# Vision tower on eight cores: undivided rows into the layer norms, a centred projection weight, the residual added by TensorE, C kept in PSUM

## The chip, the cores and the metric

One Trainium2 chip, all 8 cores, one launch. The metric is the device time of the slowest core in microseconds. TensorE is named PE in the profile, VectorE DVE, ScalarE ACT, GpSimd POOL, SyncE SP.

## The reference

```python
# tokens: 64 images, 64 patches of 768 values, a weight of its own for every patch n
q, k, v = (einsum('bnf,nfd->bnd', flat, W) + b for W, b in qkv)      # d = 192
scores = einsum('bnd,cnd->nbc', q, k) / sqrt(192)                    # over the images, per patch
attn = einsum('nbc,cnd->bnd', softmax(scores), v)
ln = (attn - mean) / sqrt(var + EPS) * ln_g + ln_b
att = ln + flat @ p1_w + p1_b
h = att @ w0 + b0; ...; h = h @ w4 + b4                              # five linear layers, nothing between them
tok = softmax(h + att @ p2_w + p2_b)
h = concat([cls_tok, tok])                                           # 65 tokens
# h + selective scan of layernorm(h)
delta = softplus(x @ Wd.T + bd); A = exp(-delta * lam); B = x @ WB.T; C = x @ WC.T
state = A * state + delta * B;  y = state * C;  h = h + y @ Wout.T + bout
# h + int8 layer of layernorm(h)
x8 = clip(round(layernorm(h) / 0.02), -128, 127)
h = h + (x8 @ weight_int8) * 0.0002 + bias
```

Everything is float32 but the int8 product.

## The kernel before, in words

Each core computes queries for its own 8 images and keys and values for all 64, so each core reads the weights of all 64 patches, 3456 KB for each of 32 pairs of patches. SP's queue brings the weights into a ring of three pairs and the patches into a ring of six; a slot is loaded again when `kq_done` or `v_done` says that TensorE has used it.

At the start TensorE folds the five linear layers and the second projection into one weight `weff` (`fold_all`, L399). From it come `pf` (the patch's direct way to the logits), a row of constants `crow`, and `gw`, `weff` times the norm's gain, which projects the normalised attention rows (L826).

The tokens are taken in five groups: the class token (8 rows, `GROUPS[0]`) and four groups of 16 patches (128 rows, one for each of 8 images and 16 patches). The order of the work is written out once, by `schedule` (L98): for each pair the key, query and value products in three parts, and between those parts the hooks of a group (`group_hooks`, L82), one hook at each of six places in a pair. Each engine walks the same list and takes its own steps, in order. The class group's hooks begin at pair `CLASS_AT`, a patch group's when its last pair is mixed, one pair later. The hooks of the last group have no pair beside them.

A patch group goes through these steps. `own` (TensorE, one pair ahead of the group's end): the constants and the patch's own part of the logits into the last 192 columns of the bank `ps_mix`. `mix`: the values weighted with the exponentials, undivided, and their sum in column 192 of the same bank. `center` (L850): reciprocal of the sum, rows times it plus the value bias, statistics, variance plus EPS to the power -0.5 on GpSimd (`inverse_deviation`, L1007), normalised rows. `xhat_turn`, `project` (L542): those rows transposed, times `gw`, added onto the own part in `ps_mix`. `soften` (L862): maximum, exponential with its sum on ScalarE, reciprocal, `h0`; statistics and power again, `xs`; GpSimd adds the bias of the scan's output to `h0` (`resid`, L1056). `token_turn`, `step_size` (L561), `split`, `stack`: products for the steps, B and C; softplus on ScalarE; the step in three bf16 parts; ScalarE copies B and C to `bc_rep` (L720). In `split` GpSimd also carries the last state of the group before into the first column of the scan (`carry`, L1027).

The scan runs over 24 tiles of 128 states in seven batches (2, 4, 4, 4, 4, 4, 2 tiles). `spread` repeats the steps over the states on TensorE, `decay` makes the input on VectorE (`scan_input`, L909, PSUM times B) and the decays on ScalarE, `scan` is one scan instruction, `read` multiplies the states with C and writes `y_buf` with the image innermost (`read_states`, L927), `output` multiplies by `wout` into `ps_o`. Then `quantise` (L942): residual, third norm, times 50, clipping and rounding in three instructions; GpSimd adds the int8 layer's bias (`h1b`); `quant_turn`, `ffn`, `finish`, `store`.

## Time and profile before

| | us |
|---|---|
| median of the 2 runs shown (480.98 to 483.33) | 482.16 |
| the profiled execution, its own time | 482.79 |
| its span, slowest core (core 4) | 481.1 |
| spans of the eight cores | 474.5 to 481.1 |

| engine, core 4 | busy us | share of the span | instructions |
|---|---|---|---|
| PE (matmuls) | 392.2 | 82% | 4506 |
| DVE | 144.9 | 30% | 387 |
| ACT | 104.3 | 22% | 348 |
| POOL | 29.4 | 6% | 88 |

139.22 MB come in by DMA. The mean granted TensorE clock lies between 0.888 and 0.907 on the eight cores; 1.00 is 2.4 GHz and 0.50 is 1.2 GHz. The chain of waits is the work that ended last, followed back from the last instruction; a piece in it is an engine's work or the time of a transfer, and "x4" counts the records in it (a float32 matmul leaves two). In the groups by shape, a line reads: line, engine, operation, output and inputs by name, shapes, count, busy time, mean of one in ns, idle time before it.

### The profile page before, as it was taken

What the parts mean: (1) busy time and instruction counts of PE and PEld (TensorE: products, weight loads), DVE (VectorE), ACT (ScalarE), POOL (GpSimd) and SP (SyncE); (2) the same over time, 40 slices, a digit from 0 to 9 for tenths busy, and PEclk for the clock granted to TensorE, in tenths of its full rate; (3) what the DMA queues carried; (4) which work ended last, traced back from release to release, by engine and by line L of the source; (5) the groups of instructions that cost most, each with busy time, mean ns of one, the idle gap of its engine ahead of it and who ended that gap; (6) DMA issues with size and microseconds to landing.
All of it is one profiled execution on the core that took longest, in us unless ns stands there. A gap on an engine that the chain in (4) does not pass through costs nothing.

```text
span 481.1 us, 10852 instructions; the slowest of 8 cores (474.5 to 481.1 us)
## 1 busy us (share of the span) xinstructions
PE 392.2 (82%) x4506; PEld 294.3 (61%) x4506; DVE 144.9 (30%) x387; ACT 104.3 (22%) x348; POOL 29.4 (6%) x88
## 2 busy tenths in 40 slices
PE   0699999788978979998769789995786999977483
PEld 0699977566645566766446557664554676744462
DVE  3000011203130317931003188210030693102395
ACT  1011111114210126311101263111011641111450
POOL 0000000100010110010001100100011101000101
PEclk9999999978995969999879899999696899978569
DMA  7999999999999999999999999999999999930000
GB/s 205 272 319 339 315 322 325 337 328 338 333 335 330 338 332 330 342 335 329 326 334 335 329 339 339 334 321 333 337 331 340 334 338 333 326 130 1 1 0 10
DMA packets 25030, 139.22 MB, mean 289 GB/s; under 512 B 2883, under 2 KB 5718, under 8 KB 16406
## 3 DMA queue, kind: packets, MB, share of 16 engines
q1 hardware_dynamic: 24390, 138.13, 86.9%
q8 instruction: 37, 0.61, 0.5%
q10 hardware_dynamic: 592, 0.40, 0.3%
q14 instruction: 11, 0.09, 0.1%
HBM read 138.12 MB, written 0.40 MB: 288 GB/s over the span
## 4 chain that ended last, share of the span: by engine, by line
PE 39%; DMA 31%; SPq 17%; DVE 6%; issue 3%; ACT 2%; POOL 1%; POOLq 0%; DVEq 0%; ACTq 0%
DMA ring<-in_wkq 29%; PE ps_w L380 13%; PE ps_kq L380 10%; PE ps_o L380 7%; SPq L362 6%; PE ps_v L380 5%; SPq L368 4%; SPq L351 4%; DMA bffn_bc<-in_bffn 3%; SPq L374 2%; PE ps_att L380 1%; DVE work L932 1%; PE ps_att L479 1%; DVE work L924 1%; SPq L339 1%
## 5 line engine op out<-in xcount | busy, mean ns | idle before, releaser
L380 PE MATMUL ps_kq<-ring,xring 128*8 128x96 f32 (+1 forms) x2304 | 132.7, 308 | 47.6 <-DMA ring<-in_wkq 45.3
L380 PEld LDWEIGHTS ps_kq<-ring,xring 128*8 128x8 f32 (+1 forms) x2304 | 97.1, 117 | 70.0 <-issue 62.4
L380 PE MATMUL ps_v<-ring,xring 128*64 128x192 f32 x768 | 86.1, 348 | 0.0
L836 DVE TENSOR_TENSOR kT_sb<-ps_att,p 96x256 f32<-96x256 f32 x32 | 13.4, 420 | 171.0 <-PE ps_att L479 171.0
L380 PEld LDWEIGHTS ps_v<-ring,xring 128*64 128x64 f32 x768 | 48.3, 141 | 21.1 <-issue 13.3
L380 PE MATMUL ps_o<-wout,work 128*128 128x192 f32 (+1 forms) x240 | 44.1, 349 | 2.5 <-DVE work L932 2.5
L740 ACT ACTIVATE work<-ps_w,neglam 128x128 f32<-128x128 f32 (+1 forms) x120 | 32.5, 348 | 33.3 <-DVE work L916 32.9
L380 PEld LDWEIGHTS ps_o<-wout,work 128*128 128x128 f32 (+1 forms) x240 | 33.6, 179 | 6.4 <-DVE work L932 5.0
L924 DVE TENSOR_TENSOR_SCAN work<-work 128x544 f32<-128x544 f32 (+3 forms) x35 | 33.0, 943 | 0.0
L703 ACT ACTIVATE probT<-ps_att 128x16 f32<-128x16 f32 x32 | 5.9, 186 | 110.7 <-PE ps_att L380 110.7
L380 PE MATMUL ps_w<-ring 128*128 128x192 f32 x72 | 15.7, 391 | 15.9 <-DMA ring<-in_w3t 11.5
L932 DVE TENSOR_TENSOR work<-work,bc_rep 128x512 f32<-128x512 f32 (+3 forms) x35 | 28.0, 801 | 0.3
L692 ACT ACTIVATE prob<-ps_att,smax 40x64 f32<-40x64 f32 x32 | 9.9, 309 | 77.2 <-DVE smax L847 76.8
L380 PEld LDWEIGHTS ps_w<-ring 128*128 128x128 f32 x72 | 15.2, 236 | 16.2 <-issue 16.2
L1024 POOL COPY xown<-xring 128x96 f32<-128x96 f32 x32 | 8.7, 305 | 234.0 <-DMA xring<-in_x 167.8
L916 DVE TENSOR_TENSOR work<-ps_w,bc_rep 128x512 f32<-128x512 f32 (+3 forms) x35 | 18.0, 514 | 15.2 <-PE ps_w L380 14.7
L681 ACT ACTIVATE kq_sb<-ps_kq 128x288 f32<-128x288 f32 x32 | 13.2, 412 | 41.8 <-PE ps_kq L380 41.8
L380 PE MATMUL ps_w<-d_stack,stack_spread 96*128 96x128 bf16 (+1 forms) x120 | 12.7, 228 | 6.2 <-ACT d_stack L730 4.6
L479 PE MATMUL ps_att<-ident,kq_sb 128*96 128x128 f32 x96 | 17.1, 287 | 0.5 <-ACT kq_sb L681 0.5
L1009 POOL TENSOR_TENSOR ve<-mv,eps 128x1 f32<-128x1 f32 (+1 forms) x14 | 2.7, 190 | 210.9 <-DVE mv L786 210.9
L380 PEld LDWEIGHTS ps_w<-d_stack,stack_spread 96*128 96x128 bf16 x120 | 8.1, 106 | 11.5 <-issue 10.9
L380 PEld LDWEIGHTS ps_att<-pick,prob 40*64 40x64 f32 x128 | 7.0, 149 | 13.3 <-issue 9.7
(127 smaller groups left out, 329.8 us busy)
## 6 DMA issues: line engine op xcount, KB each, us to landing
ring<-in_wkq SPq DMA_DIRECT2D x64, 1152.0 KB, 27.3
ring<-in_wv SPq DMA_DIRECT2D x64, 576.0 KB, 27.0
xring<-in_x SPq DMA_DIRECT2D x16, 768.0 KB, 27.5
ring<-in_w3t SPq DMA_DIRECT2D x2, 1152.0 KB, 11.6
work<-in_w2t SPq DMA_DIRECT2D x1, 2304.0 KB, 17.9
wout<-in_w1t SPq DMA_DIRECT2D x1, 2304.0 KB, 23.8
wout<-in_wout SPq DMA_DIRECT2D x1, 2304.0 KB, 12.5
ring<-in_w SPq DMA_DIRECT2D x1, 576.0 KB, 4.5
```

The lines of the kernel that those rows point to most:

```text
L351: sp.dma_start(xring[:, slot:slot + 2, :, :, :].rearrange("p n k e c -> p (n k e c)"), a["x"][i]).then_inc(x_loaded[i % XRING], 16)
L362: sp.dma_start(ring[:, at:at + PIECE], a["wkq"][n, i]).then_inc(kq_loaded[n % RING][i], 16)
L368: sp.dma_start(ring[:, at + i * PIECE // 2:at + (i + 1) * PIECE // 2], a["wv"][n - 1, i]).then_inc(v_loaded[(n - 1) % RING][i], 16)
L380: return nc.tensor.matmul(o, l, r, start=start, stop=stop, skip_group_check=True)
L479: last = nc.tensor.transpose(ps_att[0:DH, i * 128:(i + 1) * 128], kq_sb[:, i * DH:(i + 1) * DH], ident[:, :])
L681: fn(kq_sb[:, :], ps_kq[:, 0:D + DH], ACT.Copy).wait_op(kq_done, n + 1, "sem-ge").then_inc(kq_copied, 1)
L692: fn(prob[:, :], ps_att[0:SR, SCORE], ACT.Exp, scale=ATT_SCALE, bias=smax[:, 1:2]).wait_op(score_bias, n + 1, "sem-ge").then_inc(weighed, 1)
L740: last = fn(segments(a_buf, g, j, j + 1)[:, :, 1:], ps_w[i % 3][:, (j - j0) * g.M:(j - j0 + 1) * g.M].rearrange("p (b t) -> p b t", t=g.T) ...
L836: v.tensor_tensor(kT_sb[:, :, :, :].rearrange("p h e c -> p (h e) c"), ps_att[0:DH, 0:256].rearrange("p (i c) -> p i c", c=NB), bk[:, n, : ...
L916: v.tensor_tensor(in_tiles(segments(db_buf, g, j0, j1)[:, :, 1:]), rep, b, ALU.mult).wait_op(rep_ps, g.b0 + i + 1, "sem-ge").then_inc(inpu ...
L924: v.tensor_tensor_scan(h_buf[:, j0 * w:j1 * w], a_buf[:, j0 * w:j1 * w], db_buf[:, j0 * w:j1 * w], 0.0, ALU.mult, ALU.add).wait_op(decay_r ...
L932: v.tensor_tensor(y_buf[:, j0 * g.M:j1 * g.M].rearrange("p (j t b) -> p j b t", t=g.T, b=OWN), in_tiles(segments(h_buf, g, j0, j1)[:, :, 1 ...
```

## The change

The rows of the attention stay undivided: with s the sum of the exponentials, `attn` is now s times the bias plus the mixed values, and the norm adds EPS times s squared to the variance (`s_eps`, a Square on ScalarE), which gives the same normalised row. The mean is taken out of the projection weight instead of the rows: `gw` loses its mean over the rows, made by two products with a matrix of 1/192 in the setup. So TensorE transposes and projects `attn` while the statistics run, and VectorE scales the product by `rstd` and adds the own part, which ScalarE has copied from `ps_mix` (`copy_own`). The softmax's division goes the same way: the second norm works on the exponentials, with EPS times their sum squared (`z_eps`, two products on GpSimd). The residual `resid` is divided on VectorE behind the normalising and added by an identity product on TensorE at the start of each group's output; the third norm reads the bank. The factor 50 is put into the third power (`grid`), and clipping and rounding take two instructions. C stays in the columns of `ps_mix` that the own part has left; only B is copied. The class group starts at pair 3.

```diff
-CLASS_AT = 4
+CLASS_AT = 3
...
-        hooks += [["center"]] + 2 * wait + [["xhat_turn"], ["project", "soften", "step_bias"]] + 2 * wait
+        hooks += [["center"]] + 2 * wait + [["attn_turn"], ["project", "soften", "step_bias"]] + 2 * wait
...
                 order.append(("copy_kq", 0, n))
+                if n + 1 in ends:
+                    order.append(("copy_own", 0, ends[n + 1]))
...
-                        sp.wait_ge(attn_read, g.g - 2)
+                        sp.wait_ge(attn_ready, g.g - 2)
...
+                pe.wait_ge(consts_ready, 4)
+                pe.wait_ge(gw_raw, 1)
+                for h in range(2):
+                    last = mm(ps_w[2][0:DH, 0:D], mean_of, gw[:, h, :], h == 0, h == 1)
+                last.then_inc(gw_mean, 1)
...
             def own(g):
...
-                if g.g > 1:
-                    pe.wait_ge(z_exp, g.g - 1)
+                pe.wait_ge(y_ready, g.b0)
...
             def mix(g, last_quadrant):
 
+                pe.wait_ge(own_copied, g.g)
...
             def project(g):
...
-                    last = mm(ps_mix[0:g.M, LOGITS], xhatT[:, h, 0:g.M], gw[:, h, :], False, h == 1)
+                    last = mm(ps_w[2][0:g.M, 0:D], attnT[:, h, 0:g.M], gw[:, h, :], h == 0, h == 1)
...
             def step_size(g):
...
-                for i in range(2):
+                for i, dst in enumerate((ps_w[2][:, 0:g.M], ps_mix[:, C_AT:C_AT + g.M])):
...
             def output(g, i):
...
-                    pe.wait_ge(h1_ready, g.g)
+                    pe.wait_ge(h1b_ready, g.g)
...
+                if i == 0 and not g.narrow:
+                    pe.wait_ge(resid_ready, g.g + 1)
+                    mm(ps_o[0:g.M, 0:D], ident[0:g.M, 0:g.M], resid[0:g.M, :], True, False)
...
+            def copy_own(g):
+
+                if g.g > 1:
+                    act.wait_ge(logits_ready, g.g - 1)
+                fn(own_sb[0:g.M, :], ps_mix[0:g.M, OWN_COLS], ACT.Copy).wait_op(own_ps, g.g, "sem-ge").then_inc(own_copied, 1)
+
+            def square_sum(g):
+
+                fn(s_eps[0:g.M, :], ps_mix[0:g.M, D:D + 1], ACT.Square,
+                   scale=EPS ** 0.5).wait_op(attn_ready, g.g, "sem-ge").then_inc(s_eps_ready, 1)
...
-                    act.wait_ge(y_ready, g.b0)
-                fn(bc_rep[:, cols], ps_w[2][:, cols], ACT.Copy).wait_op(bc_ps, g.g + 1, "sem-ge").then_inc(bc_ready, 1)
+                    act.wait_ge(input_ready, g.b0)
+                fn(b_rep[:, 0:g.M], ps_w[2][:, 0:g.M], ACT.Copy).wait_op(bc_ps, 2 * g.g + 1, "sem-ge").then_inc(bc_ready, 1)
...
             def center(g):
...
-                v.reciprocal(rsum[0:M, :], ps_mix[0:M, D:D + 1]).wait_op(mixed, g.g, "sem-ge").then_inc(attn_rsum, 1)
-                v.scalar_tensor_tensor(attn[0:M, :], ps_mix[0:M, 0:D], rsum[0:M, :], bv_ring[0:M, g.g % 2, :],
-                                       ALU.mult, ALU.add).wait_op(attn_rsum, g.g, "sem-ge").then_inc(attn_read, 1)
-                stats(0, attn[0:M, :], g, g.g, attn_read, g.g)
-                normalise(0, xhat, attn[0:M, :], g, g.g).then_inc(xhat_ready, 1)
+                v.scalar_tensor_tensor(attn[0:M, :], bv_ring[0:M, g.g % 2, :], ps_mix[0:M, D:D + 1], ps_mix[0:M, 0:D],
+                                       ALU.mult, ALU.add).wait_op(mixed, g.g, "sem-ge").then_inc(attn_ready, 1)
+                stats(0, attn[0:M, :], g, g.g, attn_ready, g.g)
 
             def soften(g):
...
-                    v.tensor_reduce(z_stat[0:M, 0:1], ps_mix[0:M, LOGITS], AXX, ALU.max,
-                                    negate=True).wait_op(proj_ps, g.g, "sem-ge").then_inc(z_max, 1)
-                    v.reciprocal(z_stat[0:M, 2:3], z_stat[0:M, 1:2]).wait_op(z_exp, g.g, "sem-ge").then_inc(z_rsum, 1)
-                    v.tensor_scalar(h0[0:M, :], e_sb[0:M, :], z_stat[0:M, 2:3], None,
-                                    ALU.mult).wait_op(z_rsum, g.g, "sem-ge").then_inc(h0_ready, 1)
-                    stats(1, h0[0:M, :], g, g.g + 1, h0_ready, g.g)
+                    dve.wait_ge(own_copied, g.g)
+                    dve.wait_ge(rstd_ready[0], g.g)
+                    v.scalar_tensor_tensor(e_sb[0:M, :], ps_w[2][0:M, 0:D], rstd[0:M, 0:1], own_sb[0:M, :],
+                                           ALU.mult, ALU.add).wait_op(proj_ps, g.g, "sem-ge").then_inc(logits_ready, 1)
+                    v.tensor_reduce(z_stat[0:M, 0:1], e_sb[0:M, :], AXX, ALU.max,
+                                    negate=True).wait_op(logits_ready, g.g, "sem-ge").then_inc(z_max, 1)
+                    stats(1, e_sb[0:M, :], g, g.g + 1, z_exp, g.g)
...
+                normalise(1, xs, e_sb[0:M, :], g, g.g + 1).then_inc(xs_ready, 1)
+                if g.g:
+                    dve.wait_ge(y_used, g.b0)
...
+                v.reciprocal(z_stat[0:M, 2:3], z_stat[0:M, 1:2]).then_inc(z_rsum, 1)
+                v.scalar_tensor_tensor(resid[0:M, :], e_sb[0:M, :], z_stat[0:M, 2:3], bout_bc[0:M, :], ALU.mult,
+                                       ALU.add).wait_op(z_rsum, g.g + 1, "sem-ge").then_inc(resid_ready, 1)
...
             def views(g, i):
...
-                b_and_c = [bc_rep[:, k * g.M:(k + 1) * g.M].rearrange("p (b t) -> p b t", t=g.T).unsqueeze(1)
-                           .to_broadcast([128, nt, OWN, g.T]) for k in range(2)]
+                b_and_c = [t.rearrange("p (b t) -> p b t", t=g.T).unsqueeze(1).to_broadcast([128, nt, OWN, g.T])
+                           for t in (b_rep[:, 0:g.M], ps_mix[:, C_AT:C_AT + g.M])]
...
             def quantise(g):
...
-                v.tensor_tensor(h1[0:M, :], product[0:M, 0:D], resid[0:M, :],
-                                ALU.add).wait_op(*done, "sem-ge").then_inc(h1_ready, 1)
-                stats(2, h1[0:M, :], g, c, h1_ready, c)
-                normalise(2, xn, h1[0:M, :], g, c).then_inc(xn_ready, 1)
-                v.tensor_scalar(xn[0:M, :], xn[0:M, :], 50.0, 127.0, ALU.mult,
-                                ALU.min).wait_op(xn_ready, c, "sem-ge").then_inc(x50_ready, 1)
-                v.tensor_scalar(xn[0:M, :], xn[0:M, :], -128.0, MAGIC, ALU.max,
-                                ALU.add).wait_op(x50_ready, c, "sem-ge").then_inc(clip_ready, 1)
-                v.tensor_scalar(q8[0:M, :], xn[0:M, :], MAGIC, None,
-                                ALU.subtract).wait_op(clip_ready, c, "sem-ge").then_inc(q8_ready, 1)
+                stats(2, product[0:M, 0:D], g, c, *done)
+                normalise(2, xn, product[0:M, 0:D], g, c).then_inc(xn_ready, 1)
+                v.tensor_scalar(xn[0:M, :], xn[0:M, :], 127.0, MAGIC, ALU.min,
+                                ALU.add).wait_op(xn_ready, c, "sem-ge").then_inc(x50_ready, 1)
+                v.tensor_scalar(q8[0:M, :], xn[0:M, :], MAGIC, -128.0, ALU.subtract,
+                                ALU.max).wait_op(x50_ready, c, "sem-ge").then_inc(q8_ready, 1)
+                v.tensor_tensor(h1b[0:M, :], product[0:M, 0:D], bffn_bc[0:M, :], ALU.add).then_inc(h1b_ready, 1)
...
+            def inverse_deviation_on_grid(g):
+                c = g.g + 1
+                p.tensor_tensor(ve[0:g.M, 2:3], mv[0:g.M, 2, 1:2], eps[0:g.M, :],
+                                ALU.add).wait_op(mv_ready[2], c, "sem-ge").then_inc(on_grid, 1)
+                p.tensor_tensor(ve[0:g.M, 2:3], ve[0:g.M, 2:3], grid[0:g.M, :],
+                                ALU.mult).wait_op(on_grid, c, "sem-ge").then_inc(var_ready[2], 1)
+                power(2, g, c)
...
                 elif step == "soften":
...
-                    p.tensor_tensor(resid[0:n.M, :], h0[0:n.M, :], bout_bc[0:n.M, :], ALU.add).then_inc(resid_ready, 1)
+                    p.tensor_tensor(z_eps[0:n.M, :], z_stat[0:n.M, 1:2], eps[0:n.M, :], ALU.mult).then_inc(z_square, 1)
+                    p.tensor_tensor(z_eps[0:n.M, :], z_eps[0:n.M, :], z_stat[0:n.M, 1:2],
+                                    ALU.mult).wait_op(z_square, n.g + 1, "sem-ge").then_inc(z_eps_ready, 1)
+                    pool.wait_ge(z_eps_ready, n.g + 1)
+                    inverse_deviation(1, n, n.g + 1, z_eps)
```

## Rows read from the trace of the kernel before

**Rows 1.** Stages, slowest core: busy us (instructions) per engine, TensorE clock, DMA share, GB/s

```profile
60.00:420.00 360.00, 309.94 (x3967) 224.33 (x3965) 112.42 (x310) 81.47 (x279) 24.36 (x70) 0.91 1.00 333
438.58:441.90 3.32, 0.42 (x2) 0.17 (x2) 1.51 (x5) 0.23 (x1) 0.74 (x2) 1.00 0.00 0
442.00:457.30 15.30, 8.65 (x36) 6.87 (x36) 5.62 (x16) 5.65 (x16) 2.23 (x5) 0.50 0.00 1
457.30:474.10 16.80, 13.54 (x62) 11.30 (x62) 15.66 (x20) 6.34 (x22) 0.00 (x0) 0.75 0.01 1
```

**Rows 2.** DMA issues, 60 to 110 us: count, KB each, us to landing

```profile
ring<-in_wkq SPq DMA_DIRECT2D x12, 1152.0 KB, 24.3
```

**Rows 3.** chain of waits, slowest core, before the scan: start us, us, what

```profile
438.60 0.18 DVE rsum L856
...
438.81 0.43 DVE attn L857
...
439.26 0.37 DVE st L785
...
439.65 0.19 DVE mv L786
...
439.92 0.19 POOL ve L1009
...
440.19 0.56 POOL rstd L1011
...
440.78 0.39 DVE attn L789
...
441.21 0.44 PE ps_w L536 x2
...
441.67 0.39 ACT xhatT L707
...
442.10 1.66 PE ps_mix L380 x4
...
443.79 0.37 DVE z_stat L868
...
444.18 0.52 ACT e_sb L761 x2
...
446.79 0.64 DVE xs L789
```

**Rows 4.** chain of waits of core 6, the projection alone

```profile
437.12 0.93 PE ps_mix L380 x4
```

**Rows 5.** VectorE groups by shape: count, busy us, mean ns, idle before

```profile
L932 DVE TENSOR_TENSOR work<-work,bc_rep 128x512 f32<-128x512 f32 x20 | 21.8, 1089 | 0.1
L916 DVE TENSOR_TENSOR work<-ps_w,bc_rep 128x512 f32<-128x512 f32 x20 | 13.4, 672 | 2.5 <-PE ps_w L380 2.1
...
L932 DVE TENSOR_TENSOR work<-work,bc_rep 128x32 f32<-128x32 f32 x5 | 0.9, 188 | 0.0
L916 DVE TENSOR_TENSOR work<-ps_w,bc_rep 128x32 f32<-128x32 f32 x5 | 0.9, 181 | 4.7 <-PE ps_w L380 4.7
...
L824 DVE TENSOR_TENSOR p<-ps_w,p 96x384 f32<-96x384 f32 x1 | 0.6, 553 | 39.8 <-PE ps_w L380 39.8
L826 DVE TENSOR_TENSOR gw<-p 96x384 f32<-96x384 f32 x1 | 0.6, 553 | 0.0
```

**Rows 6.** GpSimd groups, all four token groups

```profile
L1056 POOL TENSOR_TENSOR resid<-h,bout_bc 128x192 f32<-128x192 f32 x4 | 2.4, 588 | 0.0
...
L1033 POOL COPY work<-work 128x192 f32<-128x192 f32 x4 | 2.1, 526 | 0.0
```

**Rows 7.** chain of waits, slowest core, behind the scan

```profile
474.13 0.37 DVE h L950
...
476.71 0.27 DVE e_sb L954
```

**Rows 8.** VectorE, one plain copy out of PSUM

```profile
L828 DVE COPY crow<-ps_o 128x192 f32<-128x192 f32 x1 | 0.4, 358 | 0.5 <-PE ps_o L380 0.5
```

More of the change, by code:

```diff
@@ L200, in vit_tower @@
         eps = sb("eps", [128, 1])
+        grid = sb("grid", [128, 1])
         lnsum = sb("lnsum", [DH, 2])
@@ L210, in vit_tower @@
         attn = sb("attn", [128, D])
-        xhat = attn
-        xhatT = sb("xhatT", [DH, 2, MMAX])
+        attnT = sb("attnT", [DH, 2, MMAX])
         e_sb = sb("e_sb", [128, D])
-        h0 = sb("h0", [128, D])
         xs = sb("xs", [128, D])
@@ L233, in vit_tower @@
         rstd = sb("rstd", [128, 3])
-        rsum = sb("rsum", [128, 1])
+        s_eps = sb("s_eps", [128, 1])
+        z_eps = sb("z_eps", [128, 1])
         z_stat = sb("z_stat", [128, 3])
@@ L249, in vit_tower @@
         p1t = xown[0:DH, :, :, :].rearrange("p s k t -> p (s k t)").rearrange("p (h k) -> p h k", h=2)
+        mean_of = attn[0:DH, 0:DH]
         def packed(t, table, name):
@@ L570, in step_size @@
                 last.then_inc(wd_ps, 1)
[L571 removed]
+                for i, dst in enumerate((ps_w[2][:, 0:g.M], ps_mix[:, C_AT:C_AT + g.M])):
                     for k in range(2):
[L573 to L575 removed]
+                        last = mm(dst, wbc[:, k, i, :, :].rearrange("p c n -> p (c n)"), tokens[k], k == 0, k == 1)
+                    last.then_inc(bc_ps, 1)
             def spread_steps(g, i):
@@ L629, in _ @@
                     mix(n, i)
-                elif step == "xhat_turn":
-                    turn_halves(ps_w[0], xhat, n, xhat_ready, n.g, xhatT_ps)
+                elif step == "attn_turn":
+                    turn_halves(ps_w[0], attn, n, attn_ready, n.g, attnT_ps)
                 elif step == "project":
@@ L757, in _ @@
                     place(n)
-                elif step == "xhat_turn":
-                    turned_copy(xhatT, n, xhatT_ps, xhatT_ready)
+                elif step == "copy_own":
+                    copy_own(n)
+                elif step == "center":
+                    square_sum(n)
+                elif step == "attn_turn":
+                    turned_copy(attnT, n, attnT_ps, attnT_ready)
                 elif step == "soften" and n.np:
-                    fn(e_sb[0:n.M, :], ps_mix[0:n.M, LOGITS], ACT.Exp, bias=z_stat[0:n.M, 0:1],
+                    act.wait_ge(logits_ready, n.g)
+                    fn(e_sb[0:n.M, :], e_sb[0:n.M, :], ACT.Exp, bias=z_stat[0:n.M, 0:1],
                        accum_out=z_stat[0:n.M, 1:2]).wait_op(z_max, n.g, "sem-ge").then_inc(z_exp, 1)
@@ L1005, in setup, with power, inverse_deviation @@
                 p.memset(eps[:, :], EPS).then_inc(pool_consts_ready, 1)
-            def inverse_deviation(i, g, count):
-                pool.wait_ge(pool_consts_ready, 2)
-                p.tensor_tensor(ve[0:g.M, i:i + 1], mv[0:g.M, i, 1:2], eps[0:g.M, :],
-                                ALU.add).wait_op(mv_ready[i], count, "sem-ge").then_inc(var_ready[i], 1)
+                p.memset(grid[:, :], 1.0 / 2500.0).then_inc(pool_consts_ready, 1)
+            def power(i, g, count):
                 p.tensor_tensor(rstd[0:g.M, i:i + 1], ve[0:g.M, i:i + 1], neghalf[0:g.M, :],
                                 ALU.pow).wait_op(var_ready[i], count, "sem-ge").then_inc(rstd_ready[i], 1)
+            def inverse_deviation(i, g, count, added):
+                p.tensor_tensor(ve[0:g.M, i:i + 1], mv[0:g.M, i, 1:2], added[0:g.M, :],
+                                ALU.add).wait_op(mv_ready[i], count, "sem-ge").then_inc(var_ready[i], 1)
+                power(i, g, count)
+            def inverse_deviation_on_grid(g):
[5 more added lines that the diff above has]
+                power(2, g, c)
             def keep_own(n):
```

77 lines of the change are left out of this document (43 added, 34 removed).

## The prediction

> **What bounds the kernel now.** I read the clocks and spans of all cores first, then the busy time by stage, then the chain of waits, then the groups of instructions by shape. The stages [rows 1] show two regimes. From 60 to 420 us the DMA share is 1.00 at 333 GB/s while TensorE, the busiest engine, works 309.94 of 360 us: the weights set the pace. A weight transfer issued early in that stretch takes 24.3 us to land [rows 2], although 1152 KB at 333 GB/s are 3.5 us, so some 20 us of other transfers stand ahead of it. Once the last weights are in, TensorE finishes the last pair, and from 438.58 us one chain runs for the last group of 128 tokens: attention norm, projection, softmax, token norm, the steps, the scan, output, quantisation. Only what shortens the stretch behind 438.58 us shortens the kernel. In the scan loop (457.3 to 474.1 us) VectorE works 15.66 of 16.8 us and is the bound; ahead of it no engine is half busy except TensorE, and the chain hands over from one to the next.
>
> **The sum, part by part.** I set new chains against the old, with each duration from the chain of waits and 0.02 to 0.08 us for each handover, as that chain has them.
>
> *From the last mixing to the normalised tokens.* Old: 438.60 to 446.79 + 0.64 = 447.43 us, 8.83 us [rows 3]. Now the undivided rows go to TensorE at once. The reciprocal goes; statistics and the power run beside transposing and projecting. New chain: adding the bias 0.47 (as L857), transposes 0.46, copy 0.43, projection, then on VectorE the logits 0.45 (a scalar_tensor_tensor as L857), maximum 0.39, exponential 0.55, statistics 0.39 and 0.26, GpSimd's 0.27 and 0.59, normalising 0.64. Without the projection this is 4.90 us. The second reciprocal and the multiplication into h0 are off the path, and so is a whole set of statistics, power and normalising. Side conditions: the power of the first norm ends at 438.60 + 0.47 + 0.39 + 0.26 + 0.27 + 0.56 = 440.55 us, the projection at the earliest at 440.89, so the logits wait for the projection. ScalarE's new Square stands ahead of the copy of the transposed rows, but it is one column and falls into the 0.46 us of the transposes; ScalarE works only 0.23 of those 3.32 us [rows 1]. The two GpSimd products for z_eps (about 0.27 each, as L1009 with its handover) run beside the statistics (0.65); exposed, they would cost 0.54.
>
> *The projection* took 1.66 us on this core and 0.93 on core 6 [rows 3, 4]. The granted clock was 1.00 (2.4 GHz) up to 441.9 us and 0.50 (1.2 GHz) from 442 on [rows 1], and the old projection began at 442.10. The new one would begin 1.36 us behind the mixing, at 439.96 us, inside the stretch that was at full clock, with transposes shortly before. I take 0.95 with its handover; 1.68 is the other end. So the new stretch takes 4.90 + 0.95 = 5.85 us and **2.98 us are saved** (2.25 at the slow end).
>
> *The token norm's normalising* stays at 0.64. Here GpSimd's residual addition leaves, but the next instruction in GpSimd's queue, the carry copy of 0.526 us [rows 6], moves up into its place behind the same power. A normalising alone took 0.39 (L789 on attn) [rows 3]; that is the other end, 0.25 better. The Trainium skill (SBUF — State Buffer, section Who interferes with whom) calls the pair of ports that VectorE and GpSimd share an exclusive lock, held for a whole instruction. By that rule the normalising would wait out the whole copy, and the sum would be 0.28 smaller. The 0.64 of the row stood behind a GpSimd addition of 0.588 [rows 6], and the two in turn would be 0.98; so I keep 0.64.
>
> *C from PSUM in the scan loop: nothing.* This is the choice that matters most. Reading the states (L932) takes 1089 ns for 512 columns, making the input (L916) 672 [rows 5], and the first reads both operands from SBUF, the second one from PSUM. If the place of the operand made this, 24 tiles, that is six times 512 columns, would give 6 x 0.417 = 2.50 us on the bounding engine. Two pairs of rows speak against it: for the class tokens the same two lines take 188 and 181 ns, and L826, two SBUF operands, takes the same 553 ns as L824 with one from PSUM. What differs in the large L932 is the write: it puts 16 neighbouring tokens eight words apart, with the class token it writes neighbours, and the diff leaves that write as it is. So 0, with 2.50 as the end to one side; to the other side the equal 553 leave nothing. ScalarE's copy of B alone is half as wide, worth under 0.1 ahead of the stacking; I count 0.04.
>
> *Behind the scan.* The addition L950 goes (0.37 + 0.02, [rows 7]). The division by the grid adds one GpSimd product, 0.27. Normalising now reads PSUM, beside an idle GpSimd: 0.358 for a copy out of PSUM [rows 8] and 0.06 for each of two pointers (L789 on attn 0.39 against L954 0.27, two pointers apart) make 0.48 instead of 0.64, the 0.64 of xs standing for the twin here. One clipping goes (0.29). Together **0.57 saved**; the bounds of the PSUM read, 0.36 and 0.64, move this by 0.15.
>
> *Costed at nothing, with their cover.* The identity product of the residual is half the records of a projection, 0.83 us at half clock, behind the fourth spreading of the loop; TensorE has 3.26 us free there and VectorE bounds. Uncovered: 0.83. The reciprocal and residual on VectorE (about 0.6) follow the normalising; VectorE is idle while TensorE transposes and makes the steps (5.62 of 15.30 us busy). The h1b addition on VectorE falls between quantising and the product, while TensorE and ScalarE work; uncovered 0.4. In the setup four more products (0.93) stand ahead of pair 0, and the groups' new waits (own on y_ready, mixing on the copied own columns, residual on the previous group's outputs) stand in queues during the streaming; the 20 us of queued transfers cover both. No transfer moves in SP's queue, and its wait for the bias ring still names the addition that reads the ring; GpSimd's keep_own stands behind the same steps as before.
>
> Sum: 2.98 + 0.04 + 0.57 = 3.6 us. The profiled execution took 482.79 us (span 481.1, 1.7 around it) and gives 479.2; it lies 0.63 above the median of the runs shown, 482.16, which gives **478.6 us**.
>
> **Rivals.**
> - *The PSUM operand was the cost of L932.* For it: 672 against 1089 ns. Against it: the class rows and 553 = 553. Then 6.1 us are saved: 476.1 us. Chance 0.15.
> - *Half clock and exposed small work.* The clock is not mine to set; if the projection still finds 0.50 and z_eps shows half its price, 2.6 us are saved: 479.6 us. For it: the 1.66 of this core; against it: the earlier start and core 6. Chance 0.14.
> - *The carry copy holds the normalising of xs back for its whole length*, 0.526 and then 0.39 instead of 0.64: 478.8 us. Against it the 0.64 behind the longer addition. Chance 0.05.
> - *Slower: the class group now falls into the catching up.* It starts one pair earlier, where TensorE works off the pairs that came in during the folding and waits for no DMA. Place: pair 3. Price: step bias, transposes and step products, 22 records at 0.93 / 4 us, 5.1 us; a stall for the token norm, 0.39 + 0.26 + 0.27 + 0.59 + 0.64 = 2.15; the setup's 0.93. If the queue of transfers ran dry, the stream would end 8.2 us later and the kernel take 482.16 - 3.6 + 8.2 = 486.8 us. It decides from the point where a weight lands 3.5 us behind its issue; the 24.3 us [rows 2] are far from it. Chance 0.04.
> - *The change does less than it says*: the first norm's power ends behind the projection, so the overlap is lost. It has 0.34 us to spare, and the loss could be some tenths; inside the range.
>
> **The numbers.** My forecast has 0.58, the rivals 0.38, 0.04 stay for what I don't see. Predicted 478.6 us. The low end takes in the PSUM operand with the uncontended normalising, 475.8, rounded to 475.6; the high end half clock and small costs, 479.6, and the 1.2 us by which single runs lay above the median: 481.0. Two per cent, 9.6 us, is about what a measurement here can tell from no change. No case reaches 472.5 us; 491.8 would need more than the slow rival. Faster 0.03, same 0.94, slower 0.03.
>
> **What would show it.** Weights still landing at DMA share 1.00 up to some 420 us. The last mixing to the end of xs in 5.9 us instead of 8.8; the projection at 0.93 at full clock; xs still 0.64 beside the carry copy. L932 still near 1089 ns for 512 columns with C in PSUM: a value near 672 makes the first rival. From the last output product to the quantised rows 0.57 us less. Wrong would I be if the stream ended later, if VectorE stopped bounding the loop because TensorE's residual product delays a spreading, or if ScalarE's Square or GpSimd's z_eps turned up in the chain of waits.

## The result, and the profile after

The changed kernel takes **478.68 us** (median of 11 runs, 477.55 to 480.63); the kernel before, in 10 runs beside it, 482.11 (480.24 to 483.33). The ratio is 0.9934, with a 95% interval from 0.9914 to 0.9953: 3.4 us between the medians, a gain clear of noise and well inside 2 per cent. Ratios, here and below, leave out the few slow runs, in which some of the cores ran longer, mostly at a lower clock; medians include them. The profiled execution took 478.58 us, its span is 476.7 on core 1. 478.6 had been predicted.

The stages of the slowest core after, cut where the work changes hands (busy us and instructions of TensorE, its weight loads, VectorE, ScalarE, GpSimd; granted clock, DMA share, GB/s), beside [rows 1]:

```profile
60.00:420.00 360.00, 308.04 (x3987) 223.88 (x3985) 110.91 (x308) 82.70 (x288) 22.94 (x74) 0.91 1.00 333
437.74:443.63 5.89, 1.95 (x10) 1.25 (x10) 2.84 (x9) 1.10 (x4) 2.39 (x8) 0.81 0.00 0
443.63:452.40 8.77, 5.10 (x23) 4.38 (x24) 2.99 (x11) 4.24 (x11) 0.37 (x1) 0.50 0.00 1
452.40:470.25 17.85, 13.23 (x72) 10.90 (x70) 16.69 (x21) 6.97 (x24) 0.00 (x0) 0.83 0.00 1
470.25:474.70 4.45, 0.65 (x4) 0.28 (x4) 2.17 (x7) 0.38 (x1) 0.93 (x3) 1.00 0.00 0
```

The streaming is as it was: DMA share 1.00, 333 GB/s, a key and query weight issued early lands after 24.7 us (24.3 in [rows 2]). What changed is the work behind the last mixing. Counted from the first instruction of VectorE behind it to the last output, it took 40.53 us on the slowest core of before and 36.94 here; over the eight cores it is 39.97 to 40.94 before and 36.91 to 36.98 here. Before, the cores differ in where TensorE's clock fell: the projection alone takes 0.93 to 1.66 us on them. The 3.59 us between the two slowest cores come in four parts:

| stretch | before, core 4 | after, core 1 | saved | forecast |
|---|---|---|---|---|
| to the end of xs | 8.83 | 5.87 | 2.96 | 2.98 |
| to the scan's first input | 8.77 | 8.76 | 0.01 | 0.04 |
| the loop, to the last output product's end | 17.91 | 17.86 | 0.05 | 0 |
| the rest | 5.02 | 4.45 | 0.57 | 0.57 |

The chain of waits of core 1, from the last mixing past xs to the step products (start us, us, what), beside [rows 3]:

```profile
436.78 0.96 PE ps_mix L386 x4
...
437.76 0.43 DVE attn L895
...
438.24 0.44 PE ps_w L547 x2
...
439.13 0.93 PE ps_w L386 x4
...
440.09 0.43 DVE e_sb L907
...
440.54 0.36 DVE z_stat L909
...
440.93 0.56 ACT e_sb L793 x2
...
441.62 0.20 POOL z_eps L1110
...
441.88 0.20 POOL z_eps L1111
...
442.22 0.19 POOL ve L1055
...
442.48 0.56 POOL rstd L1051
...
443.07 0.56 DVE xs L821
...
444.37 0.39 ACT xsT L734
...
444.81 2.17 PE ps_w L386 x8
```

The statistics and the power of the first norm are gone from the chain; the rows are transposed 0.04 us after they are written. The projection begins 1.37 us behind the first VectorE instruction instead of 3.50, and takes 0.93 on every core, where [rows 3, 4] had 1.66 and 0.93. Two things are not as forecast: the two products of GpSimd for z_eps stand in the chain, and xs takes 0.56 instead of 0.64.

The groups of VectorE by shape after (count, busy us, mean ns, idle before), beside [rows 5]:

```profile
L979 DVE TENSOR_TENSOR work<-work,ps_mix 128x512 f32<-128x512 f32 x20 | 21.5, 1075 | 0.1
L961 DVE TENSOR_TENSOR work<-ps_w,b_rep 128x512 f32<-128x512 f32 x20 | 13.4, 672 | 2.5 <-PE ps_w L386 2.1
L821 DVE TENSOR_SCALAR e_sb<-ps_o,mv,rstd 128x192 f32<-128x192 f32 x4 | 1.9, 477 | 4.8 <-POOL rstd L1051 4.8
```

L979 reads C in PSUM and takes 1075 ns for 512 columns, 14 ns less than L932 with C in SBUF. The normalising of the third norm, now from PSUM, takes 477 ns; 480 had been worked out.

### The profile page after: what moved, and what is told of

Read it like the earlier page. It is cut to its first block, busy times and chain, and to the rows that moved or that the text cites. A ratio compares the mean times of both kernels' runs of the same rounds, so it can differ in the third digit from the quotient of the medians.

```text
span 476.7 us, 10924 instructions; the slowest of 8 cores (467.3 to 476.7 us)
## 1 busy us (share of the span) xinstructions
PE 387.7 (81%) x4520; PEld 292.4 (61%) x4520; DVE 142.4 (30%) x383; ACT 104.8 (22%) x356; POOL 27.4 (6%) x94
## 4 chain that ended last, share of the span: by engine, by line
PE 38%; DMA 30%; SPq 21%; DVE 5%; issue 3%; ACT 3%; POOL 1%; POOLq 0%; ACTq 0%; DVEq 0%
DMA ring<-in_wkq 27%; PE ps_w L386 13%; PE ps_kq L386 10%; SPq L368 8%; PE ps_o L386 7%; SPq L374 5%; PE ps_v L386 4%; SPq L357 3%; SPq L380 3%; DMA bffn_bc<-in_bffn 2%; ACT d_stack L757 2%; PE ps_att L386 1%; DVE work L979 1%; DVE work L969 1%; SPq L345 1%
## 5 line engine op out<-in xcount | busy, mean ns | idle before, releaser
L386 PE MATMUL ps_kq<-ring,xring 128*8 128x96 f32 (+1 forms) x2304 | 130.8, 307 | 51.2 <-DMA ring<-in_wkq 51.1
L386 PE MATMUL ps_v<-ring,xring 128*64 128x192 f32 x768 | 84.4, 342 | 0.0
L386 PE MATMUL ps_o<-wout,work 128*128 128x192 f32 (+1 forms) x240 | 42.2, 339 | 3.6 <-DVE work L979 3.6
L386 PEld LDWEIGHTS ps_o<-wout,work 128*128 128x128 f32 (+1 forms) x240 | 32.4, 173 | 7.4 <-DVE work L979 4.9
L979 DVE TENSOR_TENSOR work<-work,ps_mix 128x512 f32<-128x512 f32 (+3 forms) x35 | 27.7, 790 | 0.3
L961 DVE TENSOR_TENSOR work<-ps_w,b_rep 128x512 f32<-128x512 f32 (+3 forms) x35 | 18.0, 514 | 16.6 <-PE ps_w L386 16.2
L1077 POOL COPY xown<-xring 128x96 f32<-128x96 f32 x32 | 9.7, 334 | 211.1 <-DMA xring<-in_x 146.3
L490 PEld LDWEIGHTS ps_att<-ident,kq_sb 128*96 128x96 f32 x96 | 9.0, 127 | 9.7 <-issue 5.9
```

The costliest lines, as they stand in the source:

```text
L386: return nc.tensor.matmul(o, l, r, start=start, stop=stop, skip_group_check=True)
L490: last = nc.tensor.transpose(ps_att[0:DH, i * 128:(i + 1) * 128], kq_sb[:, i * DH:(i + 1) * DH], ident[:, :])
L961: v.tensor_tensor(in_tiles(segments(db_buf, g, j0, j1)[:, :, 1:]), rep, b, ALU.mult).wait_op(rep_ps, g.b0 + i + 1, "sem-ge").then_inc(inpu ...
L979: v.tensor_tensor(y_buf[:, j0 * g.M:j1 * g.M].rearrange("p (j t b) -> p j b t", t=g.T, b=OWN), in_tiles(segments(h_buf, g, j0, j1)[:, :, 1 ...
```

## The experiments

"The stretch", "the loop" and "the end" are the table's first, third and fourth rows. The runs were made on three chips, on one of which (runs 3, 6, 8 and 9) the kernel before took 485.52 us, on the others 482.59; so times are compared as ratios to the kernel before on the same chip, and stages directly, since those behind the last mixing agree between the chips wherever the code is the same.

**1. C copied to SBUF.**

```diff
+ fn(c_rep[:, 0:g.M], ps_mix[:, C_AT:C_AT + g.M], ACT.Copy)   # ScalarE, behind the stacking
...
- for t in (b_rep[:, 0:g.M], ps_mix[:, C_AT:C_AT + g.M])]
+ for t in (b_rep[:, 0:g.M], c_rep[:, 0:g.M])]
```

> Only C goes back to SBUF: ScalarE copies it behind the stacking, where it has nothing else to do, and the reads of the states take it from there. Theory (the place of the operand costs nothing, the read is held by its stepped write): the 512-column reads take 1.08 to 1.09 us as before instead of 1.075, and the kernel stays at 478.7 us, within 0.5. Rival (the operand in PSUM is what saved): the reads cost 0.4 us more each and the kernel is 2.5 us slower, 481.2.

Ratio 0.9913 (0.9891 to 0.9934), median 478.46. The loop takes 17.90 instead of 17.86:

```profile
L985 DVE TENSOR_TENSOR work<-work,c_rep 128x512 f32<-128x512 f32 x20 | 21.7, 1087 | 0.1
```

The place of C is worth 12 ns a read and 0.04 us in the loop. The forecast's choice between 0 and 2.50 holds.

**2. y written to neighbouring words.** The rows of a group come out with the images first, so the identity of the residual's product becomes a permutation and the output is put in order when it is collected.

```diff
- v.tensor_tensor(y_buf[...].rearrange("p (j t b) -> p j b t", t=g.T, b=OWN),
+ v.tensor_tensor(y_buf[...].rearrange("p (j b t) -> p j b t", t=g.T, b=OWN),
...
- mm(ps_o[0:g.M, 0:D], ident[0:g.M, 0:g.M], resid[0:g.M, :], True, False)
+ mm(ps_o[0:g.M, 0:D], perm[0:g.M, 0:g.M], resid[0:g.M, :], True, False)
```

> The read of the states writes neighbouring words: y_buf holds the patches of an image side by side, the residual is added through a permutation instead of the identity, and the output's rows come in another order, which the host lays out. Theory (the stepped write is the whole surplus): a 512-column read falls from 1.075 to 0.67 to 0.70 us, the scan loop of the last group is six times 0.38, 2.3 us, shorter, the kernel 476.4 us. Rival one (it is the reading of two streams): reads stay at 1.07 and the kernel at 478.7. Rival two (TensorE at half clock or ScalarE bounds the loop next): the reads fall, the loop by less than 1.2 us, the kernel is at 477.5 to 478.4.

Ratio 0.9885 (0.986 to 0.991), median 476.91. The same groups:

```profile
L973 DVE TENSOR_TENSOR_SCAN work<-work 128x544 f32<-128x544 f32 x20 | 25.7, 1283 | 0.0
L983 DVE TENSOR_TENSOR work<-work,ps_mix 128x512 f32<-128x512 f32 x20 | 13.5, 677 | 0.1
```

With C still in PSUM the read falls from 1075 to 677 ns: the stepped write was the surplus over L961. That is 2.10 ns a column against 1.32. The Trainium skill (Vector Engine (DVE) Microarchitecture Reference, section 5.2 Measured stream behaviour on trn2) says that a port keeps its full rate only with runs of at least two neighbouring words, and gives 2.5 ns a column for a destination stepping by 24 words; the trace agrees on the direction, with a smaller price at eight words.

The loop gains 1.66 us, from 17.86 to 16.20, not the 2.4 that the read's durations sum to. The chain shows where the rest went; one batch of it in each kernel, the changed one first:

```profile
459.62 1.06 DVE work L979
460.68 1.10 DVE work L969
461.78 0.07 DVE work L961
```

```profile
458.83 0.67 DVE work L983
459.50 1.20 DVE work L973
460.70 0.07 DVE work L965
```

The read gives 0.39 and the scan behind it shows 0.10 more. The scan itself takes nearly the same (1273 and 1283 ns); but its record began 0.15 us before the end of the long read and begins only 0.08 before the end of the short one. So a batch costs 2.38 instead of 2.67 us, 0.29 less. The end is 4.61 to 4.75 on all cores instead of 4.45; on core 1 the int8 product in it takes 0.52 instead of 0.35, at a granted clock of 0.50 instead of 1.00. In all the work behind the last mixing takes 35.43 to 35.60 us, 1.3 to 1.5 less than in the changed kernel.

**3. Both: y to neighbours, C in SBUF.** The edits of 1 and 2 together.

```diff
- for t in (b_rep[:, 0:g.M], ps_mix[:, C_AT:C_AT + g.M])]
+ for t in (b_rep[:, 0:g.M], c_rep[:, 0:g.M])]
...
- v.tensor_tensor(y_buf[...].rearrange("p (j t b) -> p j b t", t=g.T, b=OWN),
+ v.tensor_tensor(y_buf[...].rearrange("p (j b t) -> p j b t", t=g.T, b=OWN),
```

> The kernel with y written to neighbouring words and, on top, C copied by ScalarE to SBUF and read from there. Theory (the stepped write was all of the surplus; the PSUM operand costs 0.01 to 0.02 a read): the read stays at 0.67 to 0.69 and the loop behind the last steps at 16.2, time about 477. Rival: with the write no longer the limit, the PSUM operand sets the 0.68; then the read falls to about 0.55 (the time of a 128x512 write with both operands in SBUF in the rows of before), the loop by some 0.5 to 0.8 to about 15.5.

479.17 us in one run, beside 485.52 for the kernel before on that chip. The loop takes 16.23 (16.20 in run 2).

```profile
L989 DVE TENSOR_TENSOR work<-work,c_rep 128x512 f32<-128x512 f32 x20 | 13.7, 683 | 0.1
```

With the write out of the way too, the PSUM operand costs nothing: 683 ns from SBUF, 677 from PSUM. The rival of the PSUM operand falls for good. (The 0.55 that the expectation gives for a 128x512 write is L826's, at 96x384 [rows 5]; the comparison of 683 with 677 does not need it.)

**4. The first norm in series again.** TensorE waits for the first norm's power before it transposes; all else as changed.

```diff
+ pe.wait_ge(rstd_ready[0], n.g)
  turn_halves(ps_w[0], attn, n, attn_ready, n.g, attnT_ps)
```

> TensorE transposes the undivided rows only when the first norm's power is done; all else as in the changed kernel. Theory (the saving is the overlap of statistics and power with transposing and projecting): the chain from the last mixing to the normalised tokens is 0.39 + 0.26 + 0.27 + 0.59 = 1.5 us longer, the projection still 0.93, the kernel at 480.2 us. Rival one (the clock has fallen by then): the projection 1.66 as well, 2.2 us, 480.9. Rival two (the overlap is worth nothing): 478.7.

481.21 us, ratio 0.9972 (0.9951 to 0.9993). The power ends 1.57 us later than the rows, and then the cores part. Projection and end of the stretch on core 3, then on core 0 (chain of waits), and the clock of core 0 by microsecond:

```profile
440.02 0.94 PE ps_w L386 x4
...
443.96 0.56 DVE xs L822
```

```profile
440.60 1.66 PE ps_w L386 x4
...
445.27 0.56 DVE xs L822
```

```profile
438.64:439.64 1.00, 0.00 (x0) 0.00 (x0) 0.05 (x1) 0.00 (x0) 0.74 (x2) 1.00 0.00 0
439.64:440.64 1.00, 0.43 (x3) 0.21 (x3) 0.00 (x0) 0.38 (x1) 0.00 (x0) 0.79 0.00 0
440.64:441.64 1.00, 1.00 (x3) 1.00 (x4) 0.00 (x0) 0.00 (x0) 0.00 (x0) 0.50 0.00 0
```

On cores 3 and 4 the projection takes 0.93 to 0.94 and the stretch 7.44; on cores 0, 2 and 6 it takes 1.66 and 8.17; the other three lie between. On core 0 TensorE had stood idle for two microseconds, and its clock fell from 1.00 (2.4 GHz) to 0.50 (1.2 GHz) as the projection began. On cores 3 and 4 it had waited as long and the clock was still at 1.00 when the projection began, so the idle time alone does not set the moment of the fall; no run here shows what does. This divides the 2.96 us of the slowest cores: 8.83 to 8.17, both with the projection at 1.66, is what the removed instructions gave net of the added ones (0.66, of it 0.08 in xs), 8.17 to 7.44 the clock (0.73), 7.44 to 5.87 the overlap (1.57).

**5. Work ahead of pair 3.** 22 products of TensorE more, to a bank not in use, where the class group now falls.

```diff
+ if step == "kq" and n == 3 and i == 0:
+     for _ in range(22):
+         mm(ps_w[0][:, 0:D], ident[:, :], bout_bc[:, :], True, True)
```

> 22 extra products (44 records of about 0.18 us, 7.9 us) on TensorE right ahead of pair 3, on operands that lie ready, the size of the slow rival's price. Theory (the queued transfers cover what TensorE does early): the last weights land when they did and the kernel stays at 478.7 us, within 0.5. Rival (TensorE sets the pace there, the stream slips): up to 7.9 us slower, 486.6.

Ratio 0.9929 (0.9906 to 0.9952), median 479.25. The streaming of core 1 with them, and its weight transfers from 60 to 110 us:

```profile
60.00:420.00 360.00, 318.46 (x4048) 232.99 (x4046) 110.80 (x308) 82.49 (x288) 21.27 (x74) 0.91 1.00 333
```

```profile
ring<-in_wkq SPq DMA_DIRECT2D x12, 1152.0 KB, 23.0
```

TensorE works 10.4 us more in this window, 7.4 of them the added products (44 of the 61 further records), and the transfers run on at 333 GB/s; the last of them end at 421.65 to 425.64 us on the eight cores, at 416.72 to 425.09 without. The queue of transfers covers 7.4 us in that place, most of the 8.2 of the slower rival, and the class group itself stands there in the changed kernel; the rival falls.

**6. Two small orders.** ScalarE writes z_eps; GpSimd's carry copy waits for xs.

```diff
+ fn(z_eps[0:n.M, :], z_stat[0:n.M, 1:2], ACT.Square, scale=EPS ** 0.5)   # behind the exponential
...
- p.tensor_tensor(z_eps[0:n.M, :], z_stat[0:n.M, 1:2], eps[0:n.M, :], ALU.mult)
- p.tensor_tensor(z_eps[0:n.M, :], z_eps[0:n.M, :], z_stat[0:n.M, 1:2], ALU.mult)
...
+ pool.wait_ge(xs_ready, g.g + 1)                                         # ahead of the carry copy
```

> The changed kernel with two small orders altered in every group: the epsilon of the folded softmax normalisation is written by ScalarE (a Square of the exponentials' sum, right behind the exponential) instead of by two POOL products, and POOL's carry copy waits until xs is written, so that it no longer runs beside the 128x384 normalising. Theory: the two products of POOL stand in the chain of waits by 0.09 us (0.74 from the end of the exponential to the end of them against 0.65 for the statistics), and the carry copy stretches the last xs from 0.39 to 0.56. Then the last xs takes 0.38 to 0.42, the stretch from the end of the last mixing to the end of xs goes from 5.87 to 5.60 to 5.65, and the kernel takes about 478.4 (0.25 less than the changed one). Rival one: the normalising is long because of its PSUM operand or its per-row scalars; then xs stays at 0.56, the stretch is 5.78, and nothing shows in the time. Rival two: the Square on ScalarE takes longer than the statistics on DVE; the stretch is then 5.87 or more.

The stretch takes 5.64 to 5.65 on all cores, and the gain stays down to the end (36.70 to 36.73 in all, 36.91 to 36.98 in the changed kernel). The ratio, 0.992 (0.9891 to 0.9948), can't show 0.23 us. The timeline of xs and the copy on core 1, the changed kernel first:

```profile
442.98 0.52 POOL L1086 COPY work<-work 128x192 f32<-128x192 f32 x1
443.07 0.55 DVE L821 TENSOR_SCALAR xs<-e_sb,mv,rstd 128x192 f32<-128x192 f32 x1 [0.98 <-POOL rstd L1051]
```

```profile
442.49 0.38 DVE L823 TENSOR_SCALAR xs<-e_sb,mv,rstd 128x192 f32<-128x192 f32 x1 [0.93 <-POOL rstd L1053]
...
443.06 0.71 POOL L1089 COPY work<-work 128x192 f32<-128x192 f32 x1 [0.61 <-DVE xs L823]
```

The copy cost xs 0.17 us, and z_eps 0.06 (5.87 - 5.64 - 0.17). Now the copy starts 0.09 us behind VectorE's residual, which takes 0.42, and itself takes 0.71 instead of 0.52: here, of two instructions side by side, the later one is stretched. In the kernel before, xs had GpSimd's residual beside it (core 4, timeline):

```profile
446.72 0.59 POOL L1056 TENSOR_TENSOR resid<-h,bout_bc 128x192 f32<-128x192 f32 x1
446.79 0.63 DVE L789 TENSOR_SCALAR xs<-h,mv,rstd 128x192 f32<-128x192 f32 x1 [0.94 <-POOL rstd L1011]
```

There xs ended 0.11 us behind GpSimd's instruction, and in the changed kernel 0.12 behind the copy, so the shorter neighbour made the shorter xs. The Trainium skill (SBUF — State Buffer, section Who interferes with whom) calls the ports that the two engines share an exclusive lock, held for a whole instruction. The rows of xs fit such a wait for the end of GpSimd's instruction, but not the prediction's sum for it, which puts a whole normalising behind the wait: xs would have ended at 443.88 (443.50 + 0.38), and it ended at 443.62. No run varies the part that is left behind the wait, so this stays a reading of the rows.

**7. The residual on VectorE again**, for the groups of 128 tokens; the rest of the end as changed.

```diff
- mm(ps_o[0:g.M, 0:D], ident[0:g.M, 0:g.M], resid[0:g.M, :], True, False)
+ v.tensor_tensor(h1[0:M, :], ps_o[0:M, 0:D], resid[0:M, :], ALU.add)
```

> One part of the change undone: for the groups of 128 tokens the residual is again added by VectorE behind the last output product, and TensorE has no product of the identity; statistics and normalising then read SBUF. All else is as changed, the h1b addition still on VectorE and GpSimd idle during the normalising. Theory of the forecast: the addition costs 0.39, the normalising 0.48 as from PSUM becomes 0.39 as the normalising of xs with GpSimd idle, so the end goes from 4.45 to 4.75, and the loop stays at 17.86, since the identity product was hidden. Rival: the 0.65 of this normalising in the kernel before came from its operand or its shape, not from GpSimd's addition beside it; then it takes 0.64 again and the end 5.00. Rival two: the identity product was on the path; then the loop becomes up to 0.8 shorter.

479.27 us in one run. The loop stays at 17.86 to 17.88: the identity product was hidden. The end takes 4.74 on cores 0, 1, 2 and 4, and up to 5.04 where the last two products run at half clock. The chain of core 0, and the normalising in the chain of the kernel before (core 4):

```profile
468.83 0.37 DVE h L997
...
471.00 0.39 DVE e_sb L820
```

```profile
476.04 0.65 DVE e_sb L789
```

The addition costs 0.39 with its handover, and normalising from SBUF without GpSimd beside it takes 0.39: the 0.65 of the kernel before came from GpSimd's addition alongside. So the new place of the residual is worth 0.29, and moving h1b off GpSimd 0.25 for a normalising that reads SBUF.

**8. Tokens in the reading order.** The copy of the transposed tokens writes them as the step products read them.

```diff
- tokens = [xsT[:, k, 0:g.M].rearrange("p (t b) -> p b t", b=OWN) for k in range(2)]
+ tokens = [xsT[:, k, 0:g.M] for k in range(2)]     # ScalarE now writes xsT as (b t)
```

> The changed kernel with the transposed tokens written by ScalarE in the order in which the step products read them, so that these products read neighbouring words instead of words eight tokens apart. The 8 products behind the last tokens take 2.17 us together, the longest stretch of TensorE in the tail. Theory: they run at half clock (granted 0.5 by then on every core), and the strided operand costs nothing; 2.17 stays, the time stays at 478.7. Rival: the strided operand is what makes them long; they fall to about half, 1.1, and the kernel to about 477.6. The copy on ScalarE takes 0.39 now and may take longer with the order changed in it, up to 0.2.

Ratio 0.9929 (0.990 to 0.9957). The chain of core 1:

```profile
442.16 0.60 ACT xsT L738
...
442.81 2.03 PE ps_w L386 x8
```

The products give 0.14 (2.03 against 2.17), the copy takes 0.21 more (0.60 against 0.39), and the stretch to the scan's first input is 0.08 longer. The theory held nearly: at clock 0.50 the step costs little.

**9. TensorE kept busy, first try.** In the last group alone, 8 products into a bank not in use behind the bias rows, 8 behind the step products.

```diff
  step_bias(n)
+ if n is GROUPS[-1]:
+     burn(8)     # and the same behind step_size(n)
```

> The changed kernel with 16 further products (128x384, float32, into a bank not used any more) on TensorE in the last group alone: 8 behind the bias rows, in the stretch in which TensorE waits for the softmax and xs, and 8 behind the step products, in which it waits for the stacking. Theory: the transposes (0.68) and the step products (2.17) behind xs are long because the clock has fallen to half after the mixing; kept busy, TensorE stays at full clock and they take about 0.42 and 1.1, 1.3 us less in all, and the kernel about 477.4. Rival one: the clock falls anyway, since the idle stretch ahead of the bias rows is enough; the products stay at 0.68 and 2.17 and the time at 478.7, or above, where the added ones are still under way when xs is ready (8 products take about 1.4 us at full clock and 2.7 at half; the wait is about 2.7). Rival two: the products are long at full clock too, because their operand steps through SBUF; then 2.17 stays with the clock at 1.0.

Ratio 0.9931 (0.990 to 0.9962). On six of the cores the fillers ran mostly at half clock, took 4.48 us and held back the transposing of xs; but they brought the clock back. On core 0, where the clock stayed at 1.00, they still took 2.87 us, twice what had been expected of them. In all the work behind the mixing takes 37.39 to 37.92 us on seven cores, longer than in the changed kernel, and 36.84 on core 0. The step products of core 1 (timeline), with the granted clock of that microsecond:

```profile
440.95 2.08 PE L386 MATMUL ps_w<-xsT,p 96*96 96x128 f32 x8 [0.47 <-ACT xsT L743]
```

```profile
441.00:442.00 1.00, 1.00 (x5) 0.82 (x6) 0.00 (x0) 0.00 (x0) 0.00 (x0) 1.00 0.00 0
```

At full clock the products still take 2.08, while the transposes fall from 0.68 to 0.44. Taken alone, neither the clock (2.17 to 2.08) nor the operand's step (2.17 to 2.03) moves them much.

**10. Runs 2 and 6 together.**

```diff
- v.tensor_tensor(y_buf[...].rearrange("p (j t b) -> p j b t", t=g.T, b=OWN),
+ v.tensor_tensor(y_buf[...].rearrange("p (j b t) -> p j b t", t=g.T, b=OWN),
...
+ fn(z_eps[0:n.M, :], z_stat[0:n.M, 1:2], ACT.Square, scale=EPS ** 0.5)
...
+ pool.wait_ge(xs_ready, g.g + 1)
```

> The two edits that showed a gain, together: y written to neighbouring words (loop 16.20 instead of 17.86, end 4.45 to 4.75) and the two small orders (epsilon of the folded normalisation on ScalarE, carry copy behind xs: stretch to the end of xs 5.64 instead of 5.87). They touch different stretches, so theory: they add. From the end of the last mixing to the last output 36.94 - 1.5 - 0.23 = 35.2 us on all cores, the kernel 1.5 to 1.7 us below the changed one, a ratio of about 0.988 to the kernel before. Rival: the carry copy, now later, arrives late at the scan, and the loop gives the 0.2 back; then the loop is 16.4 and the sum 35.4.

Ratio 0.9888 (0.9848 to 0.9929), median 477.53 beside 482.59. Stretch 5.64, loop 16.20, 35.05 to 35.35 in all: in the stages they add, while the ratio does not tell this run from run 2.

**11. That, short fillers in each of TensorE's waits, and run 8.** One product while the rows are written, one while they are copied, 7 behind the bias rows, one while the tokens are copied, 9 behind the step products, in the last group alone.

```diff
  mix(n, i)
+ fill(n, 1 if i else 0)      # mm(ps_v[:, 0:D], ident, bout_bc, True, True), GROUPS[-1] only
...
  turn_halves(ps_w[0], attn, n, attn_ready, n.g, attnT_ps)
+ fill(n, 1)
...
  step_bias(n)
+ fill(n, 7)
...
  turn_halves(ps_w[0], xs, n, xs_ready, n.g + 1, xsT_ps)
+ fill(n, 1)
...
  step_size(n)
+ fill(n, 9)
```

> The same, and on top, in the last group alone, products that fill TensorE's waits so that its clock does not fall (1 while the undivided rows are written, 1 while they are copied, 7 behind the bias rows, 1 while the tokens are copied, 9 behind the step products), and the tokens copied in the order in which the step products read them. Theory: the step products took 2.08 at the granted clock 1.00 with the stepped operand and 2.04 at 0.50 without, so each of the two alone holds them up; with both gone they take about 1.1. Then the transposes 0.44 instead of 0.68, the step products 1.1 instead of 2.17, the tokens' copy 0.60 instead of 0.39, the first spreading 0.2 less: about 1.3 us less than without, 33.9 us from the end of the last mixing to the last output, and the kernel 2.8 to 3 us below the changed one. Rival one: the clock falls in spite of the fillers; the fillers behind the bias rows then end 2 us late and the tail is longer than without. Rival two: the step products are bound by something else (their weight loads); they stay at 2.0, and the tail is 35.0.

Median 476.40 beside 482.59, ratio 0.9869 (0.9824 to 0.9914). The chain of core 0, and the clock there:

```profile
442.49 0.44 PE ps_w L548 x2
...
442.95 0.61 ACT xsT L752
...
443.60 1.13 PE ps_w L387 x8
```

```profile
443.00:444.00 1.00, 0.64 (x5) 0.40 (x4) 0.00 (x0) 0.55 (x1) 0.77 (x2) 1.00 0.00 0
444.00:445.00 1.00, 1.00 (x12) 1.00 (x11) 0.00 (x0) 0.25 (x1) 0.00 (x0) 1.00 0.00 0
```

With the clock at 1.00 and neighbouring words together the step products take 1.13 on all cores. Counted as in the table, the work behind the last mixing takes 33.88 to 34.04 us, against 36.91 to 36.98 for the changed kernel: the fastest version here. The intervals of the two ratios just touch, at 0.9914; what shows the 3.0 us is this stretch on all eight cores.

## Why the prediction was right, and where its terms were off

*What bounds the kernel.* Right. Stream and landing times are unchanged, run 5 shows the spare time of the queue, and every saving lies behind the last mixing.

*The stretch to xs, 2.98.* The mechanism is right and so is the sum, 2.96; run 4 shows its parts. Two of its terms were mis-sized, and that they cancel is luck. **xs beside the carry copy** was put at 0.64 after a twin with a GpSimd addition of 588 ns; it took 0.56 beside a copy of 516, and run 6 gives 0.39 without one. The twin was the wrong one to copy the figure from: the stretched xs ends 0.11 to 0.12 us behind its neighbour on GpSimd, whichever that is. **z_eps was costed at nothing**, hidden behind the statistics (0.65). Between the end of the exponential and the start of `ve` lie 0.74 us: two products of 0.20, with handovers of 0.07 to 0.14 us to and on GpSimd's queue where VectorE's own take 0.02, stand in the chain instead of the statistics, and 0.06 us of them are exposed by run 6. The prediction had named this as what would show it wrong, and it did turn up in the chain, far under its price of 0.54.

*The projection at full clock, 0.95.* Right on all eight cores (0.93). Run 4 confirms the reason, the earlier start: 1.57 us later, three cores have it at 1.66 and only two at 0.93 to 0.94.

*C from PSUM, nothing.* Right in its reason, and the size is small instead of nothing: 14 ns a read, 0.05 in the loop, and 0.04 given back when undone (run 1). Runs 2 and 3 show that the stepped write made the difference.

*B's copy, 0.04.* Missed: 0.01. ScalarE has less to copy, but the stacking behind it waits for the first part of the step from VectorE, not for ScalarE; the chain there goes over VectorE's `d_part` to `d_stack`.

*Behind the scan, 0.57.* Right in the sum and in the two terms that could be checked: normalising from PSUM 0.477 against 0.48, and the residual's addition 0.39 (run 7).

*The total.* The parts add up to 3.59, as forecast, and the median lies 0.1 us from the forecast. Both are closer than the working deserves: the errors in xs and z_eps, and those in B's copy and C's read, offset each other, and the interval of the ratio is 1.9 us wide.

*Costed at nothing.* The identity product is hidden (run 7), the setup and the class group are covered (run 5 for the latter), VectorE's h1b (0.35) lies beside the transposing of the quantised rows, and ScalarE's Square is not in the chain.

*The rivals.* The PSUM operand (476.1) falls by runs 1 to 3. Half clock with exposed small work (479.6) fails in its larger half, the clock. The carry copy as a full stop (478.8) falls by the 0.56 of xs against the 0.92 that it would need; if xs did wait for the copy's end, as the rows of run 6 allow, little of it was left to do behind. The slower one (486.8) falls by run 5. The last one, the overlap lost to the norm's power, did not come: on core 1 the power ends at 439.69 and the projection at 440.06, 0.37 us to spare where 0.34 had been worked out.

## What to carry to other kernels

Where two lines of like size cost differently, compare all that differs between them, the order of the write first: here the shape that writes neighbours told that the place of an operand was not the cause, and mending the stepped write gave 1.66 us in the loop (1.3 to 1.5 in all), against the 3.59 that the whole change gave. What is hidden by a small margin should be costed with the handovers of its own engine's queue, not with the instructions' durations alone (z_eps: two products of 0.20 took 0.74 with them). And when a step resists two cures tried singly, try them together before putting it down to something else.

## What the runs showed that was not expected

- The step products are held up by two things of about the same size, each hidden behind the other: 2.17 us at clock 0.50 with stepped tokens, 2.08 at 1.00 with stepped tokens, 2.03 at 0.50 with neighbouring ones, 1.13 with both mended.
- Short products in each wait held the granted clock at 1.00 from the last mixing through the step products; 8 in one place, begun as the clock fell, ran mostly at 0.50 themselves and took 4.48 us.
- Between GpSimd and VectorE the instruction that started later was the one stretched: xs took 0.56 instead of 0.39 when the copy was 0.09 us ahead, and the copy kept its 0.52; the copy took 0.71 when VectorE's residual was 0.09 ahead, and the residual kept its 0.42. The stretched xs ended 0.11 to 0.12 us behind GpSimd's instruction, whether that took 0.59 or 0.52.
- The scan begins before the instruction ahead of it has ended, by 0.15 us behind the long read and 0.08 behind the short one, so 0.10 of the 0.39 us that a shorter read gave was taken back.
